# Graph attention over 100,000 edges: the transposed selection matrix built by VectorE from broadcast rows instead of by TensorE transposes

**Profiler page.** How to read it: one execution, slowest core, us unless ns; L and a number is a source line. 1 busy time by engine, 2 the same in 40 slices (tenths; PEclk the granted TensorE clock), 3 DMA queues, 4 the chain that set the end, 5 groups by cost and what they waited for, 6 DMA issues and landing times.

```text
span 2880.9 us, 60152 instructions
## 1 busy us (share of the span) xinstructions
PE 2247.9 (78%) x14170; PEld 1821.1 (63%) x14171; DVE 2049.4 (71%) x6533; ACT 1628.4 (57%) x4235; POOL 1781.3 (62%) x1900
## 2 busy tenths in 40 slices
PE   3999967766678887887888886667787877777787
PEld 3999933345556666666666654556666666666665
DVE  4777757856677778778877864667777676777773
ACT  3777635554456566656666634455555666565552
POOL 5011034557777777777777713777777777777771
PEclk9999968769999999999999987999999999999998
DMA  6767614233334344434434412333333333333331
GB/s 141 232 204 231 191 54 121 90 94 105 105 103 120 108 118 118 119 115 119 118 108 119 117 39 79 105 105 105 111 112 112 111 111 112 110 107 110 112 110 37
DMA packets 188105, 334.11 MB, mean 116 GB/s; under 512 B 39604, under 2 KB 98298, under 8 KB 187851
## 3 DMA queue, kind: packets, MB, share of 16 engines
q0 software_dynamic: 82704, 223.04, 27.1%
q1 hardware_dynamic: 105017, 108.23, 12.6%
q10 hardware_dynamic: 130, 0.40, 0.0%
HBM read 295.96 MB, written 20.72 MB: 110 GB/s over the span
## 4 chain that ended last, share of the span: by engine, by line
POOL 34%; PE 24%; issue 19%; DVE 16%; DVEq 2%; DMA 2%; ACT 1%; SPq 1%; POOLq 0%; ACTq 0%
POOL arena L1746 34%; PE bank L838 7%; DVE aggregate L1873 3%; PE bank L843 2%; DVE arena L1901 2%; PE bank L1485 2%; PE bank L1834 2%; PE bank L1488 2%; PE bank L1495 1%; PE bank L1486 1%; PE bank L1130 1%; PE bank L1113 1%; DVE bn L1233 1%; PE bank L1825 1%; DVEq L1862 1%
## 5 line engine op out<-in xcount | busy, mean ns | idle before, releaser
L1746 POOL DMA_INDIRECT arena<-kv_rows,idx_stage x1664 | 1605.8, 965 | 614.4 <-issue 498.0
L1834 PE MATMUL bank<-arena 128*128 128x136 f32 x3328 | 602.8, 314 | 267.4 <-DVE aggregate L1873 265.0
L1834 PEld LDWEIGHTS bank<-arena 128*128 128x128 f32 x3328 | 472.0, 203 | 384.7 <-DVE aggregate L1873 269.9
L1873 DVE TENSOR_TENSOR aggregate<-bank,aggregate 128x136 f32 x1664 | 495.1, 298 | 203.3 <-DVE aggregate L1873 103.0
L1825 PE MATMUL bank<-queries,arena 128*128 x3328 | 498.2, 297 | 118.9 <-DVE arena L1901 116.5
L1825 PEld LDWEIGHTS bank<-queries,arena 128*128 128x128 f32 x3328 | 449.3, 210 | 149.9 <-issue 149.2
L1767 ACT ACTIVATE arena<-iota_n,at_negdst 128x128 f32<-128x128 f32 x1664 | 527.7, 391 | 12.3 <-issue 8.9
L1901 DVE TENSOR_TENSOR arena<-bank,arena 128x512 f32<-128x512 f32 x416 | 286.1, 688 | 257.9 <-DMA arena<-kv_rows,idx_stage 169.3
L1791 ACT ACTIVATE arena<-arena 128x32 f32<-128x32 f32 x416 | 94.2, 226 | 632.8 <-DVE arena L1923 632.3
L1810 PE MATMUL bank<-ident,arena 128*128 128x128 f32 x1664 | 279.6, 295 | 73.7 <-ACT arena L1772 67.9
L1913 DVE TENSOR_REDUCE arena<-arena 128x32 f32<-128x512 f32 x416 | 285.4, 686 | 59.8 <-DVE arena L1901 50.3
(11 more groups left out here) (268 smaller groups left out, 2678.3 us busy)
## 6 DMA issues: line engine op xcount, KB each, us to landing
arena<-in_edge_attr_dram SPq DMA_DIRECT2D x248, 256.0 KB, 2.9
arena<-kv_rows,idx_stage POOLq DMA_INDIRECT x1664
kv_rows<-arena SPq DMA_DIRECT2D x24, 512.0 KB, 3.9
x_stream<-arena SPq DMA_DIRECT2D x24, 256.0 KB, 2.6
queries<-arena SPq DMA_DIRECT2D x24, 256.0 KB, 2.7
arena<-in_x_dram SPq DMA_DIRECT2D x12, 256.0 KB, 4.2
arena<-aggregate SPq DMA_DIRECT2D x12, 256.0 KB, 4.4
x_rows<-arena SPq DMA_DIRECT2D x12, 256.0 KB, 3.7
```

The source lines that it names most:

```text
L1746: pool.indirect_dma_start(kv[:, n, :], None, kv_dram[l], bass.IndirectOffsetOnAxis(idx_stage[:, half % 2, n:n + 1], 0)).then_inc(Z.kv_in[s ...
L1834: pe.matmul(sums_of(j), sel[:, r % SEL_SLOTS, j, :], msg[:, r % 2, j, :], start=True, stop=True).then_inc(Z.sum, 1)
L1873: dve.tensor_tensor(a, sums_of(j), a, ALU.add).then_inc(Z.added, 1)
```

**Starting point.**

| | before |
|---|---|
| median of 3 | 2880.54 us (2877.57 to 2886.75) |
| the profiled execution | 2883.04 us, span 2880.9 us |
| PE busy | 2247.9 us (78%) |
| DVE busy | 2049.4 us (71%) |
| ACT busy | 1628.4 us (57%) |
| POOL busy | 1781.3 us (62%), of it the gathers 1605.8 us |
| HBM traffic | 295.96 MB read, 20.72 MB written |
| granted clock of TensorE | 0.914 of full speed |

**Task.**

```python
for l in range(L):                       # L = 2
    ...                                  # layer norm, positions, degree
    q, k, v = (xp @ W + b for W, b in ...)   # 6250 x 128 each
    att = einsum('ehd,ehd->eh', q[dst], k[src]) / 4
    att = nan_to_num(clip(att, -50, 50))
    ex = exp(att - segment_max(att, dst)[dst])
    alpha = ex / (segment_sum(ex, dst)[dst] + 1e-16)
    aggr = segment_sum(v[src] * alpha, dst)
    x = x + (aggr @ Wo[l] + bo[l])
    x = x + (gelu(layernorm(x) @ W1[l] + b1[l]) @ W2[l] + b2[l])
```

**Patch.** VectorE now makes `sel_t` directly. The destinations of every step, relative to its tile and negative, are written to DRAM once (`dst_dram`). SyncE loads the 512 values of a quad, broadcast to all 128 partitions, into one of four slots of `dst_rows`. VectorE compares them with each partition's own negative number (`minus_own`), which gives `sel_t` for the quad in one instruction, three quads ahead of its use. The transposes of TensorE and the copy of ScalarE are gone. The two PSUM banks that the transposes used now hold a second quad of sums, so TensorE waits for the additions of the quad before last and not of the last. `sel` has 4 slots instead of 8, and is built two quads ahead instead of five.

```diff
-SEL_SLOTS = 8
+SEL_SLOTS = 4
+ROW_SLOTS = 4
...
+            dve.tensor_scalar(minus_own[:, :], node_id_i[:, 0:1], -1.0, None, ALU.mult)
...
         def sp_between(sp, n):
             if n == 3:
+                sp.wait_ge(s_rel, AT.no + 1)
+                sp.dma_start(dst_dram.rearrange("(k p) e -> p k e", p=P), AT.rel).then_inc(s_dst_out, 16)
                 sp_table(sp, AT)
+                sp.wait_ge(s_dst_out, 16)
...
-        ATT_BANK = ((0, 1), (2, 3), 4)
-
-        def sums_of(j):
-            return bank[:, ATT_BANK[2] + j // 2, j % 2 * 256:j % 2 * 256 + MW]
+        SPREAD_BANK, SUM_BANK = (2, 3), (4, 5, 0, 1)
+
+        def sums_of(r, j):
+            return bank[:, SUM_BANK[r % 2 * 2 + j // 2], j % 2 * 256:j % 2 * 256 + MW]
...
         def sp_attention(sp, l):
+            k0 = l * AT_QUADS
...
+            def load_rows(k, r):
+                if not (isinstance(k, int) and k < ROW_SLOTS):
+                    sp.wait_ge(Z.selt, k0 + k - ROW_SLOTS + 1)
+                sp.dma_start(dst_rows[:, r % ROW_SLOTS, :], dst_dram[bass.ds(k * QUAD, QUAD), :].rearrange("q e -> (q e)")
+                             .partition_broadcast(P)).then_inc(Z.rows[r % ROW_SLOTS], 16)
 
             def body(i, first, last):
                 for r in range(QUADS):
+                    k = i * QUADS + r
+                    if not (last and r + ROW_SLOTS >= QUADS):
+                        load_rows(k + ROW_SLOTS, r)
                     update(i, r)
+            for n in range(ROW_SLOTS):
+                load_rows(n, n)
...
-            def copy_t(k, r):
-                act.wait_ge(Z.selt, k0 + k + 1)
-                if not (isinstance(k, int) and k < SELT_SLOTS):
-                    act.wait_ge(Z.qe, k0 + k - SELT_SLOTS + 1)
-                act.activation(sel_t[:, r % SELT_SLOTS, :, :], bank[:, ATT_BANK[0][r % 2], :].rearrange("p (j e) -> p j e", j=QUAD),
-                               ACT.Copy).then_inc(Z.selt_sb, 1)
...
-                    if not (last and r + 3 >= QUADS):
-                        copy_t(k + 3, r + 3)
-                    if not (last and r + 5 >= QUADS):
-                        select(k + 5, r + 5, (i * QUADS + r + 5) * QUAD, False)
+                    if not (last and r + 2 >= QUADS):
+                        select(k + 2, r + 2, (i * QUADS + r + 2) * QUAD, False)
...
-            def transposes(k, r):
-                pe.wait_ge(Z.sel, k0 + k + 1)
-                if not (isinstance(k, int) and k < 2):
-                    pe.wait_ge(Z.selt_sb, k0 + k - 1)
-                for j in range(QUAD):
-                    m = pe.transpose(bank[:, ATT_BANK[0][r % 2], j * P:(j + 1) * P], sel[:, r % SEL_SLOTS, j, :], ident[:, :])
-                m.then_inc(Z.selt, 1)
...
             def spread(k, r, tiles):
 
-                pe.wait_ge(Z.selt_sb, k0 + k + 1)
+                pe.wait_ge(Z.selt, k0 + k + 1)
...
             def sums(k, r):
                 pe.wait_ge(Z.msg, k0 + k + 1)
+                pe.wait_ge(Z.sel, k0 + k + 1)
                 for j in range(QUAD):
-                    if j % 2 == 0 and not (isinstance(k, int) and k < 1):
-                        pe.wait_ge(Z.added, (k0 + k - 1) * QUAD + j + 2)
-                    pe.matmul(sums_of(j), sel[:, r % SEL_SLOTS, j, :], msg[:, r % 2, j, :],
-                              start=True, stop=True).then_inc(Z.sum, 1)
+                    if j % 2 == 0 and not (isinstance(k, int) and k < 2):
+                        pe.wait_ge(Z.added, (k0 + k - 2) * QUAD + j + 2)
+                    m = pe.matmul(sums_of(r, j), sel[:, r % SEL_SLOTS, j, :], msg[:, r % 2, j, :], start=True, stop=True)
+                    if j % 2 == 1:
+                        m.then_inc(Z.sum, 2)
...
+            def select_t(k, r, count):
+
+                dve.wait_ge(Z.rows[r % ROW_SLOTS], 16 * (k0 // ROW_SLOTS + count))
+                dve.tensor_tensor(sel_t[:, r % SELT_SLOTS, :, :].rearrange("p j e -> p (j e)"), dst_rows[:, r % ROW_SLOTS, :],
+                                  minus_own[:, :].to_broadcast([P, QUAD * P]), ALU.is_equal).then_inc(Z.selt, 1)
...
+                    if not (last and r + 3 >= QUADS):
+                        select_t(k + 3, r + 3, i * (QUADS // ROW_SLOTS) + (r + 3) // ROW_SLOTS + 1)
                     dve.wait_ge(Z.qe, k0 + k + 1)
```

More of the change, by code:

```diff
@@ L82 @@
 FULL = UNITS - 1
-ARENA = (2 * KV_SLOTS * D + (SEL_SLOTS * QUAD + QUAD + SELT_SLOTS * QUAD) * P + 2 * QUAD * D + 2 * QUAD * (MW + 3 * HEADS)
+ARENA = (2 * KV_SLOTS * D + (SEL_SLOTS * QUAD + QUAD + SELT_SLOTS * QUAD + ROW_SLOTS * QUAD) * P + 2 * QUAD * D + 2 * QUAD * (MW + 3 * HEADS)
          + UNIT * (4 * D + 2 * P + FF + 3 * D))
@@ L136, in gnn_kernel @@
         es_start_dram = dram("es_first_edge", [ES.steps], I32)
+        dst_dram = dram("at_relative_dst", [AT.steps, AT_EDGES])
         xcur = sb("x_stream", [P, NT, D])
@@ L147, in gnn_kernel @@
         minus_past = sb("minus_past", [P, 2])
+        minus_own = sb("minus_own", [P, 1])
         half_neg = sb("minus_half", [P, UNIT])
@@ L255, in gnn_kernel @@
         dist = area.take(QUAD * P).rearrange("p (j n) -> p j n", j=QUAD)
+        dst_rows = area.take(ROW_SLOTS * QUAD * P).rearrange("p (k e) -> p k e", k=ROW_SLOTS)
         sel_t = area.take(SELT_SLOTS * QUAD * P).rearrange("p (k j e) -> p k j e", k=SELT_SLOTS, j=QUAD)
@@ L326, in gnn_kernel @@
         s_again = sem("rows_gathered_in_order")
+        s_dst_out = sem("relative_dst_written")
         s_wprep = sem("weights_mixed")
@@ L1704, in __init__ @@
                 self.dist = sem("dist_ready")
+                self.rows = sems("dst_rows_loaded", ROW_SLOTS)
                 self.selt = sem("selt_ready")
-                self.selt_sb = sem("selt_copied")
                 self.qe = sem("q_spread")
@@ L1795, in act_attention @@
             select(1, 1, QUAD, False)
-            for n in range(3):
-                copy_t(n, n)
-                select(n + 2, n + 2, (n + 2) * QUAD, False)
             run_bodies(act, body)
@@ L1824, in spread @@
                 for j in range(QUAD):
-                    m = pe.matmul(bank[:, ATT_BANK[1][r % 2], j * D:(j + 1) * D], sel_t[:, r % SELT_SLOTS, j, :],
+                    m = pe.matmul(bank[:, SPREAD_BANK[r % 2], j * D:(j + 1) * D], sel_t[:, r % SELT_SLOTS, j, :],
                                   q_all[:, bass.ds(tiles[j], 1), :].rearrange("p t d -> p (t d)"), start=True, stop=True)
@@ L1841, in body @@
                         ahead = load_tiles((k + 2) * QUAD, (min(GROUP, QUADS - 2 - r) if last else GROUP) * QUAD)
-                    if not (last and r + 4 >= QUADS):
-                        transposes(k + 4, r + 4)
                     if not (last and r + 2 >= QUADS):
@@ L1848, in body @@
                     update(i, r)
-            for n in range(4):
-                transposes(n, n)
             begin = load_tiles(0, 2 * QUAD)
@@ L1865, in load_tiles, with add @@
                 return tiles
-            def add(k, j, tile):
+            def select_t(k, r, count):
+                dve.wait_ge(Z.rows[r % ROW_SLOTS], 16 * (k0 // ROW_SLOTS + count))
+                dve.tensor_tensor(sel_t[:, r % SELT_SLOTS, :, :].rearrange("p j e -> p (j e)"), dst_rows[:, r % ROW_SLOTS, :],
+                                  minus_own[:, :].to_broadcast([P, QUAD * P]), ALU.is_equal).then_inc(Z.selt, 1)
+            def add(k, r, j, tile):
                 dve.wait_ge(Z.sum, (k0 + k) * QUAD + j // 2 * 2 + 2)
@@ L1872, in add @@
                 a = agg[:, bass.ds(tile, 1), :].rearrange("p t c -> p (t c)")
-                dve.tensor_tensor(a, sums_of(j), a, ALU.add).then_inc(Z.added, 1)
+                dve.tensor_tensor(a, sums_of(r, j), a, ALU.add).then_inc(Z.added, 1)
             def weigh(k, r):
@@ L1898, in body @@
                     s = r * QUAD % KV_SLOTS
+                    if not (last and r + 3 >= QUADS):
+                        select_t(k + 3, r + 3, i * (QUADS // ROW_SLOTS) + (r + 3) // ROW_SLOTS + 1)
                     dve.wait_ge(Z.qe, k0 + k + 1)
                     dve.wait_ge(Z.kv_in[s // QUAD], 16 * QUAD * (k0 // KV_QUADS + i * HALVES + r // KV_QUADS + 1))
-                    dve.tensor_tensor(prod[:, r % 2, :, :], bank[:, ATT_BANK[1][r % 2], :].rearrange("p (j d) -> p j d", j=QUAD),
+                    dve.tensor_tensor(prod[:, r % 2, :, :], bank[:, SPREAD_BANK[r % 2], :].rearrange("p (j d) -> p j d", j=QUAD),
                                       kv[:, s:s + QUAD, 0:D], ALU.mult).then_inc(Z.prod, 1)
@@ L1910, in join @@
                         if not (first and r < 2):
-                            add(k - 2, j, tiles[(r % GROUP - 2 + behind) * QUAD + j])
+                            add(k - 2, r, j, tiles[(r % GROUP - 2 + behind) * QUAD + j])
                     dve.wait_ge(Z.prod, k0 + k + 1)
@@ L1928, in dve_attention @@
                 stage_first()
+            for n in range(3):
+                select_t(n, n, 1)
             run_bodies(dve, body)
@@ L1932, in dve_attention @@
```

(2 more changed lines are left out.)

**Outcome.** Run time went up by 2.0%.

| | before | after |
|---|---|---|
| median of 10 | 2880.09 us (2869.66 to 2889.71) | 2939.21 us (2931.48 to 2944.5) |
| ratio, 95% interval | | 1.0203 (1.0182 to 1.0223) |
| profiled execution | 2883.04 us, span 2880.9 us | 2934.59 us, span 2932.4 us |
| TensorE busy | 2247.9 us | 2138.8 us |
| VectorE busy | 2049.4 us | 2292.3 us |

A forecast was written before the change was run, and what follows sets the result against it. The prediction took GpSimd's gathers to bound the attention layers, with VectorE tight. A steady part of 0 and layer ends of +5 to +30 us gave 2895 us, 15 us more than before, range 2862 to 2960.

The forecast's parts named there:

- The direction: Whole kernel: chance 0.52 slower, 0.30 within 0.3%, 0.18 faster.
- what bounds the kernel before: Both attention layers: gathers set the pace, 1.27 us each, 5.07 us per quad; ScalarE and TensorE behind, VectorE tight.
- steady part 0: Inside the attention layers, away from their ends: the change adds 0 us, as gathers still set the pace.
- VectorE's idle time: Attention layers: 86 of 400 us idle; compares take 53 us, leaving about 33 us, or 8%.
- catch up on the gathers: VectorE after a node update: 4.4 us per quad against 5.2; gain falls from 1.5 to 0.8 us.
- 963 ns as fixed: GpSimd in the attention layers: each gather takes 963 ns, with no lengthening by the change counted.
- the ends: Ends of the two attention layers: VectorE backlog of 5 to 20 us each, +5 to +30 us in the sum.
- room in the DMA queues: Attention layers: the added 256 KB load per quad fits, at a DMA share of 0.39 to 0.41.

**Why the prediction missed its size.**

**The cause.** The 128x512 compare on VectorE, one per quad (four gathers of the rows of k and v for 128 edges), costs the whole loss. Added alone to the kernel before, with no row loads and the transposes in place, it took the time from 2876.55 to 2934.24 us, ratio 1.0202 (1.0177 to 1.0226); the change itself is 1.0203 (1.0182 to 1.0223). With the row loads kept and the compare cut to 4 of 512 columns (it leaves out the rest of the selection matrix) the changed kernel takes 2876.44 us, ratio 0.999 (0.9971 to 1.001). That the compare alone costs as much as the whole change is because two smaller parts, the relief of TensorE and ScalarE, and the loads of the broadcast rows, are each worth about 11 us and cancel. In the first attention layer the compare costs VectorE time that was not there, in the second it makes the gathers longer.

**The direction was right, the size was not.** I forecast 2895 us, 15 us more, with a chance of only 0.52 for slower; it is 2939.21, 59 us more. The time lies inside the range (2862 to 2960), but the loss is close to four times the one forecast.

**Right, with a limit: what bounds the kernel before.** The prediction said that the gathers set the pace, 963 ns plus 0.30 us of issue each, with TensorE and ScalarE behind them. So GpSimd runs: it hardly ever waited. But in the middle of the first layer VectorE, with 83.4 us for 16 quads, was already slower than the gathers with 81.3, and only the slots, which hold the gathered rows of 8 quads, hid it. At the end of the layer it stood 27.0 us behind, from the start of the last gather to the start of the weighing of its v, which frees the slot. The compare takes about the 687 ns forecast: 689.

**Wrong: "steady part 0".** This is the step that failed. I charged the compare against VectorE's idle time, 86 of 400 us, and found 33 us left. That idle time was not free. In 417 us in the middle of the first layer before the change 88 us were idle: 20 between its own additions to the aggregate, 9 between the product and the reduction that needs it, 13 in waits for TensorE and ScalarE, 20 ahead of the product in 10 gaps of up to 3.7 us for which the trace shows no releaser, and the rest in smaller pieces. In this stretch, where VectorE never waited for gathers, it went through 16 quads in 83.4 us before, 17.6 of them idle, and in 87.6 us after, 12.6 of them idle. So of the 11.0 us that 16 compares take, about 5 found room, and most of the rest became time. The prediction had also worked out that VectorE would catch up on the gathers by 0.8 us a quad and work off stalls of some 10 us in 13 of 16 quads. Back to back it did take 4.31 us a quad, near the 4.4 forecast, but only about 7 of 16 quads ran so; in the others came the instructions and stalls of the node update, up to 8.3 us in one quad. Over the 16 it lost ground. Late in the first layer the slots were used up, GpSimd had to wait, and the layer went from 1055.4 to 1093.3 us between its first and last gather, with 22.4 us of pauses. With an equally long reduction added to the kernel before, in place of the compare, the gathers became shorter and the first layer stayed at 1092.9 us (1093.2 with the compare), which shows that VectorE sets it. The second layer has a lighter node update (no next q, k, v to make), and there were no such pauses.

**Missing: the gathers get longer.** I took 963 ns as fixed. It is an average over 947 ns and some gathers of up to 1.48 us, and nearly all of those are the ones that begin while VectorE runs a 128x512 instruction with two inputs in SBUF: the weighing before the change (26.7 of 30.0 us of excess), and the weighing and the compare after it (60.6 of 61.5 us). This made the gathers 31.6 us longer over both layers and is all of the 15.5 us that the second layer lost; in the first, where VectorE sets the time, it adds nothing of its own. The reduction of the same length, with one SBUF input, gave a second layer of 1056.1 us where the compare gave 1066.9 and the kernel before 1055.0. The Trainium skill has a rule that fits, in "GPSIMD Engine Reference", section "Key points": GpSimd shares its SBUF interfaces with VectorE, and contends with VectorE instructions in a 2-port mode or with two SBUF inputs. This case's trace agrees: 0.173 us more on average for the 197 gathers that began inside the compare.

**Half right: the ends.** I forecast 5 to 30 us there, from a backlog of VectorE of 5 to 20 us at the end of each layer. The stretch between the layers grew by 5.1 us, and the start and the end were 7.0 us shorter together. The backlog, the distance between the last gather of the layer and its weighing, grew from 27.0 to 33.3 us in the first layer, and in the second it did not grow (8.6 and 7.9 us). Beneath the 5.1 us lie two larger parts. With the compare cut to 4 columns and without the row loads GpSimd waits 81.3 us between the layers, where it waited 96.0: the relief of TensorE and ScalarE is worth 15 us there, and 11 us in all (2865.52 us, ratio 0.9959, 0.9945 to 0.9974), and the backlog is down to 9.3 us, as VectorE goes through 16 quads of the first layer in 81.4 us in place of 83.4. The full change takes it back: 100.7 us. The compare is what does it, as without the row loads the wait is still 99.3 us.

**Off by a little: the row loads.** I said that there was room in the DMA queues. They cost about 11 us, with the compare or without it, a fifth of what the compare costs; with it the difference is not clear of noise. The mechanism was not separated; without the compare part of it is in the gathers (972 against 967 ns, 9 us).

**Not needed for the loss: TensorE's clock.** The granted clock fell from 0.914 to 0.843 with less work on TensorE. With the compare alone it was 0.913 at full loss; with neither compare nor loads it was 0.85 and the kernel faster than before. Whether the lower clock takes a little of that gain was not separated.

**What to carry to other kernels.**

An engine's idle share is no budget for new work: measure how long it takes over a whole period, its stalls included, where it does not wait for the engine that sets the pace, and compare that with the period of the latter. A buffer between the two can hide for a thousand microseconds that one is slower, so look at how the distance between them grows. Moving work off two engines with real slack onto a third that was already full in one layer lost 59 us and gained 11. Where GpSimd's gathers set the pace, 128x512 VectorE instructions with both inputs in SBUF are paid twice, once on VectorE and once in the gathers; look at the distribution of the gather's duration, not at its mean, and count by what VectorE was doing.

**What the runs showed of the hardware.**

- A gather of 128 rows took 947 ns at the median in the kernel before and in the one after, and up to 1.48 us. Nearly all of the long ones began inside a VectorE 128x512 fp32 instruction with two SBUF inputs (mean excess 0.12 to 0.19 us over all of them, 0.25 for the weighing in the kernel with the scalar form of the compare); in those that began inside the product, of equal length and with one input in PSUM, or inside a reduction with one SBUF input, nothing of note was lost.
- Taking the second input from one of two such instructions does not take its share away for certain: with the scalar form of the compare its own share fell by 28 us and that of the weighing rose by 29 us. What is shown is where the time fell, not why.
- The scalar form took 482 ns at the median for 512 fp32 columns (527 on average, 475 to 725), against 683 at the median for the two-input form: a ratio of 0.71. The Trainium skill, "VectorE: DVE Perf Modes", section "The perf-mode tier table", has fp32 `tensor_scalar` in SBUF at twice the rate of `tensor_tensor` (1227 against 2293 ns for 2048 elements, a ratio of 0.54). The gain here is smaller; at this one length no run separates the rate from a fixed part.
